# The decays' running sums of a gated delta-rule kernel by DMA from device memory, with one GpSimd select, in place of TensorE's products

## The chip, the cores and the metric

One Trainium2 chip, eight cores. The same program runs on all eight, each on its own share of the rows, and no core talks to another while it runs. The metric is the device time of the slowest core in microseconds; lower is better. One execution of the kernel was profiled, and the profile shown is that of core 5, the slowest. TensorE appears in it as PE (weight loads as PEld), VectorE as DVE, ScalarE as ACT, GpSimd as POOL and SyncE, which issues most DMAs, as SP.

## What is computed

A layer of linear attention with gates (the gated delta rule), a residual with layer norm, a mixture of experts, and another residual with layer norm. What matters here is the first part. For each of 32 value heads, in order of time:

```python
beta = sigmoid(b)
g = -exp(A_log) * softplus(a + dt_bias)
def step(S, inp):
    qt, kt, vt, gt, bt = inp
    S = S * exp(gt)
    delta = (vt - kt @ S) * bt
    S = S + outer(kt, delta)
    return S, qt @ S
```

The kernel works on blocks of 128 rows (a chunk). Inside a chunk it needs, for each pair of rows j and i with j at or before i, the decay between them: exp(g[j+1] + ... + g[i]) times beta[j], and zero for i before j. With G the running sum of g over the chunk this is exp(G[i] - G[j] + log beta[j]). That table of 128 x 128 per chunk and value head is called `decay` in the kernel.

## The kernel before

**Stages.** `build_prepare` loads the rows and the first weights, makes constants (`upto`, `after`, masks), computes log beta and g for all chunks, and from them the tables that the rest reads: `tab_c` (exponentials of the running and total sums of g), `tab_b` (log beta) and `tab_g` (g itself, as a high and a low part). `build_attention` runs the 16 key heads. `build_moe` runs eight experts. A phase ends with a barrier of all engines.

**Groups.** A group g is one key head and one kind (PRE, the 512 rows that only build the state, or OWN, the 512 rows whose output this core gives). There are 32 groups; each has 4 chunks of 2 value heads, so 8 units of 128 x 128.

**Order.** Every engine runs a list written out by hand: `FIRST`, then `ORDER` for each round 3 to 14 (two groups a round), then `LAST`. A name such as `D_1/0:0` is a part, the kind of its group and how many rounds it lags. An engine does its list in order, so a part that waits holds up all behind it on that engine. The parts that matter here:

- `S_0`, `S_1` (`spread_decays`, L1608 to L1618, GpSimd): a select writes `spread`, the values g[m] kept where i is at or after m, for half of the units, high and low part, 1024 values a partition. It waits until TensorE has read the `spread` of the half before.
- `D_0`, `D_1` on TensorE (`decay_sums`, L951 to L963): three products into the bank `front`, one of 16-bit type that adds -30000 below the diagonal (L960) and two of `spread` (L962), 512 columns each. They wait for the select and for the reader of `front` before them. The bank `front` is also used by `B_kk`, `B_qk` and `B_t2`.
- `D_0`, `D_1` on ScalarE (`decays`, L1238 to L1252): four exponentials of 128 x 128 from `front`, with `tab_b` as bias, into `decay` (one buffer). They wait for the products and for the readers of the last group's `decay`.
- `D_1` on GpSimd (`last_decays`): copies the last column into `last_decay`, which the key scalings (`L_key`, `F_key`) need.
- `B_kk` and `B_qk` on VectorE (L1425): multiply the key and query products with `decay` into `b_t` and `m_t`. GpSimd's `B_kk` (L1629) sets the diagonal, `B_round` the first pairs.
- `B_q0` to `B_q5` and `B_x0` to `B_x5`: the six levels of the inverse. At each, TensorE's product (L1001) goes to VectorE (L1452, masks it; ScalarE L1291 at the last two), then to TensorE (L1013, L1019), then to ScalarE (L1271, L1276), and its result to TensorE's next L1001.
- `L_...` and `F_...`: the chunk by chunk recurrences of both kinds (products at L1034 and L1045 on TensorE, sums on VectorE, copies on ScalarE).
- `A_...`: projections (L660), the convolution (three taps on VectorE, L1390), and transposes (L934, L947). `W_0` to `W_3`, `W_z`: the next head's weights are rounded on ScalarE (L1159) and split on GpSimd (L1590).

**SyncE's queue.** It issues, in a list of its own, the weight loads of the heads (`load_weights`, L857) and `w_o` (L861). A weight load waits until GpSimd has split the weights in that buffer (`w_lo`), a load of `w_o` until the output product of two heads before is done.

**Fillers.** `keep_clock` issues transposes of a constant at the places in `CLOCK_FILL`, 22 of them ahead of `A_t0/0`, for TensorE's clock. They come before that part's own wait.

## Time and profile before

| | |
|---|---|
| median of 3 runs | 1156.53 us |
| the three runs | 1156.53, 1271.2, 1142.13 us |
| span of the profiled execution, core 5 | 1141.1 us |
| spans of the eight cores in it | 1134.1 to 1141.1 us |
| mean granted TensorE clock of core 5 | 0.987 |
| busy: PE, DVE, ACT, POOL | 1100.0, 882.5, 878.5, 629.8 us |
| packets moved by DMA, core 5 | 33.10 MB |

The span is from the first to the last instruction of the slowest core. The profiled execution's own time isn't given separately; the fastest run, 1142.13 us, is 1.0 us above this span. Busy time is that in which an engine worked on an instruction; PE's matmuls overlap, and their ends are modelled, so that a PE shown as busy may still hide short waits. In a timeline each line has the start in us, the length in us, engine, line, operation, the tiles out and in, and in brackets the idle time ahead of it with what ended it.

### The profile page before, as it was taken

Reading aid. Unit: us, or ns where it says so; the run is one execution under the profiler, and the core shown is the slowest. Engines: PE = TensorE matmul, PEld = TensorE weight load, DVE = VectorE, ACT = ScalarE, POOL = GpSimd, SP = SyncE. Lnnn points to the kernel's source line nnn. Section 1 sums busy time; section 2 is a strip of 40 time slices with the busy share of each in tenths; the row PEclk is TensorE's granted clock in tenths of the full one; section 3 lists DMA queues with packets and bytes.
Section 4 is the critical chain, followed back from the end, with each engine's and each line's share of the span. In section 5 each row is a group of like instructions: output and inputs, shape, how many; then the busy total and the mean of one; then the engine's idle time right before and its main releaser. Section 6 shows DMA issues by size and latency. Waiting matters only on the chain. (4 is left out here: it accounts for less than half of the span.)

```text
span 1141.1 us, 30124 instructions; the slowest of 8 cores (1134.1 to 1141.1 us)
## 1 busy us (share of the span) xinstructions
PE 1100.0 (96%) x10633; PEld 977.6 (86%) x10633; DVE 882.5 (77%) x1957; ACT 878.5 (77%) x2369; POOL 629.8 (55%) x695
## 2 busy tenths in 40 slices
PE   8799999999999999999999999999999998799997
PEld 8677888989898989898988889898988887688887
DVE  2778889898989898989888988888888864444445
ACT  3399898989898989898989898998988863244441
POOL 3245456565655555555656565656555542278762
PEclk8899999999999999999999999999999999999999
DMA  2100000000000000000000000001000020133200
GB/s 73 47 6 20 16 6 18 27 20 21 20 20 20 25 16 25 16 24 16 25 16 26 15 25 16 25 15 30 11 11 12 10 76 1 50 117 125 98 1 19
DMA packets 38561, 33.10 MB, mean 29 GB/s; under 512 B 5264, under 2 KB 34192, under 8 KB 38416
## 3 DMA queue, kind: packets, MB, share of 16 engines
q1 hardware_dynamic: 37440, 31.08, 9.0%
q8 instruction: 89, 1.46, 0.5%
q14 instruction: 56, 0.46, 0.1%
q10 hardware_dynamic: 976, 0.10, 0.1%
HBM read 30.65 MB, written 0.52 MB: 27 GB/s over the span
## 5 line engine op out<-in xcount | busy, mean ns | idle before, releaser
L1390 DVE SCALAR_TENSOR_TENSOR at_conv<-bank,conv_w,at_conv 128x511 f32<-128x511 f32 x336 | 250.0, 744 | 5.0 <-ACT at_tail L1182 1.6
L660 PE MATMUL bank<-x_s,w_s 128*128 128x512 f32 (+1 forms) x768 | 197.0, 390 | 0.9 <-PEq L328 0.9
L660 PEld LDWEIGHTS bank<-x_s,w_s 128*128 128x128 f32 x768 | 131.9, 190 | 22.0 <-issue 1.1
L1614 POOL TENSOR_SCALAR_AFFINE_SELECT at_spread<-tab_g 128x1024 fp32r<-128x1024 f32 x64 | 76.1, 1188 | 61.3 <-PE bank L962 47.5
L1452 DVE TENSOR_TENSOR at_x_l<-bank,level_mask 128x512 f16<-128x512 f32 x128 | 88.0, 687 | 26.0 <-PE bank L1001 25.1
L1045 PE MATMUL bank<-at_resid_r,at_inv_t 128*128 128x128 f32 x512 | 104.7, 290 | 3.2 <-ACT at_resid_r L1301 1.6
L1271 ACT ACTIVATE at_inv<-bank 128x512 f16<-128x512 f32 x160 | 97.5, 610 | 11.7 <-PE bank L1019 9.6
L1629 POOL TENSOR_SCALAR_AFFINE_SELECT at_b_t<-at_b_t 128x1024 f32<-128x1024 f32 x32 | 40.0, 1251 | 117.3 <-DVE at_b_t L1425 117.3
L1653 POOL TENSOR_TENSOR at_k_dec<-at_k_tok,at_last_decay 128x256 f32<-128x256 f32 x112 | 68.4, 613 | 65.4 <-PE bank L1045 65.2
L1276 ACT ACTIVATE at_inv_h<-bank 128x512 f16<-128x512 f32 x160 | 97.6, 610 | 0.0
L1178 ACT ACTIVATE at_conv<-bank,conv_w 128x512 f32<-128x512 f32 x112 | 79.1, 706 | 19.8 <-PE bank L660 14.1
L1045 PEld LDWEIGHTS bank<-at_resid_r,at_inv_t 128*128 128x128 f32 x512 | 81.2, 190 | 13.1 <-DVE at_resid_r L1488 4.6
L1045 PE MATMUL bank<-at_w_val,at_b_t 128*128 128x128 f32 x512 | 81.4, 286 | 2.4 <-DVE at_o_tok L1527 1.5
L1001 PEld LDWEIGHTS bank<-at_inv,at_b_h 128*128 128x128 f16 x1536 | 62.5, 98 | 23.9 <-issue 9.9
L1401 DVE SCALAR_TENSOR_TENSOR at_silu<-at_silu,at_conv 128x512 f32<-128x512 f32 x112 | 79.9, 724 | 2.5 <-ACT at_silu L1191 2.4
L1013 PE MATMUL bank<-at_inv_h,at_x_l 128*128 128x64 f16 x1536 | 77.7, 193 | 3.0 <-DVE at_x_l L1452 2.6
L1497 DVE TENSOR_TENSOR at_w_val<-at_w_val,bank 128x256 f32<-128x256 f32 x128 | 53.5, 418 | 34.4 <-PE bank L1045 32.0
L1001 PE MATMUL bank<-at_inv,at_b_h 128*128 128x64 f16 x1536 | 77.4, 193 | 2.0 <-ACT at_inv L1262 1.2
L1637 POOL TENSOR_TENSOR at_inv_h<-at_b_t,pair_mask 128x1024 f16<-128x1024 f32 x32 | 77.5, 2423 | 2.5
L1788 PE MATMUL bank<-moe_xT,moe_w_s 128*128 128x512 f32 x336 | 77.7, 390 | 0.1
L1249 ACT ACTIVATE at_decay<-bank,tab_b 128x128 f32<-128x128 f32 x256 | 75.1, 409 | 2.6 <-PE bank L962 2.3
L1045 PE MATMUL bank<-at_w_val,at_k_dec 128*128 128x128 f32 x448 | 74.7, 289 | 2.4 <-DVE at_w_val L1497 0.8
(200 smaller groups left out, 3100.3 us busy)
## 6 DMA issues: line engine op xcount, KB each, us to landing
w_raw<-in_w_proj SPq DMA_DIRECT2D x60, 128.0 KB, 2.5
moe_w_raw<-in_w SPq DMA_DIRECT2D x14, 512.0 KB, 5.3
at_w_o<-in_w_out SPq DMA_DIRECT2D x16, 256.0 KB, 3.3
w_raw<-in_w_proj SPq DMA_DIRECT2D x15, 256.0 KB, 3.1
moe_wo_raw<-in_wo SPq DMA_DIRECT2D x7, 512.0 KB, 6.4
w_raw_first<-in_w SPq DMA_DIRECT2D x2, 512.0 KB, 5.9
w_raw<-in_w_proj SPq DMA_DIRECT2D x1, 768.0 KB, 10.4
pre_x_pre<-in_x SPq DMA_DIRECT2D x1, 512.0 KB, 4.4
```

The costliest lines, as they stand in the source:

```text
L660: last = nc.tensor.matmul(out, w_s[:, a, kt, j * P:(j + 1) * P], x_s[:, b, kt, cols], start=(n == 0), stop=(n == KT * 3 - 1))
L1001: last = mm(bank_b[0][:, u * P // 2:(u + 1) * P // 2], b_h[:, g % 2, u, :], even_blocks(inv[:, g % 2, u, :], s), start=True, stop=True)
L1013: last = mm(bank_b[1][:, u * P // 2:(u + 1) * P // 2], x_l[l][:, u, :], odd_blocks(inv_h[:, g % 2, u, :], s), start=True, stop=True)
L1045: last = mm(c_bank(name, on)[:, h * P:(h + 1) * P], lhs_of(on, h), rhs[:, on.kind, h, :], start=True, stop=True)
L1178: last = copy(conv[:, j % 2], bank[:], ACT.Copy, scale=conv_w[:, g // KINDS, tap:tap + 1])
L1271: copy(even_blocks(inv[:, g % 2], s), bank_b[0][:].rearrange(shaped, u=UNITS, s=s), ACT.Copy).then_inc(inv_ready[l].sem, 1)
L1276: copy(odd_blocks(new, s), bank_b[1][:].rearrange(shaped, u=UNITS, s=s), ACT.Copy).then_inc(inv_t_ready[l].sem, 1)
L1390: tap = nc.vector.scalar_tensor_tensor(rows, ahead, weight, rows, ALU.mult, ALU.add)
L1401: nc.vector.scalar_tensor_tensor(silu[:, j % 2], silu[:, j % 2], 1.0, conv[:, j % 2], ALU.add, ALU.mult).then_inc(silu_done[j], 1)
L1452: nc.vector.tensor_tensor(even_blocks(x_l[l][:], s), bank_b[0][:].rearrange("p (u k s) -> p u k s", u=UNITS, s=s), mask.to_broadcast([P, U ...
L1637: nc.gpsimd.tensor_tensor(inv_h[:, g % 2], b_t[:, g % SLOTS], consts["pair_mask"][:].unsqueeze(1).to_broadcast([P, UNITS, P]), ALU.mult).t ...
L1788: last = mm(psum[2 * (m % 2) + w][:], w_of(e, a, w, kt)[:, m * P:(m + 1) * P], xT[:, x, kt, :], start=(n == 0), stop=(n == 3 * KT - 1))
```

## The change

The running sums G, which `build_prepare` had already computed for `tab_c`, are copied out of PSUM (`g_sums`), transposed on TensorE so that a chunk's 128 sums lie in one row (`g_rows`), and written to a tensor in device memory (`g_store`, 128 KB). For each group, SyncE then loads the rows of its 8 units into `decay` with a source that repeats over the 128 partitions (512 KB in packets of 1 KB). One select on GpSimd fills the places below the diagonal with -1e9, and ScalarE takes the exponentials in place. `tab_b` now holds log beta minus G. The two selects into `spread`, the three products of each `D_0` and `D_1` on TensorE, `tab_g`, the constants `after`, `after_r` and `below` go. `decay` has two buffers. The lists lose TensorE's `D_0` and `D_1` and GpSimd's `S_1`; the other entries and the fillers stay.

```diff
-CONST_STEPS = 9 + 6 + 4 * MASK_LEVELS
+DECAY_SLOTS = 2
+CONST_STEPS = 8 + 5 + 4 * MASK_LEVELS
@@ ORDER, FIRST, LAST: the list "tensor" loses every D_0 and D_1, the list "gpsimd" every S_1
-FRONT_BANK_USES = ["D_0", "D_1", "B_kk", "B_qk", "B_t2"]
+FRONT_BANK_USES = ["B_kk", "B_qk", "B_t2"]
-BEFORE_FIRST = -30000.0
+BEFORE_FIRST = -1e9
@@ build_prepare, sync
+            sp.wait_ge(rows_copied, 1)
+            sp.dma_start(g_store.rearrange("k c h i -> (c h) k i"), g_rows[:]).then_inc(g_stored, 16)
@@ build_prepare, scalar
-            for q in range(2):
-                src = by_head(psum[6 + q][:, 0:NCHUNK * HV].rearrange("p (c h) -> p c h", h=HV))
-                copy(tab_c[:, q].rearrange("p k c h -> p c k h"), src, ACT.Exp).then_inc(decay_exp, 1)
+            totals = psum[7][:, 0:NCHUNK * HV].rearrange("p (c h) -> p c h", h=HV)
+            for q, sums in ((1, totals), (0, g_sums[:])):
+                if q == 0:
+                    act.wait_ge(g_copied, 1)
+                copy(tab_c[:, q].rearrange("p k c h -> p c k h"), by_head(sums), ACT.Exp).then_inc(decay_exp, 1)
@@ build_prepare, tensor
+            pe.wait_ge(g_copied, 1)
+            for kind in range(KINDS):
+                last = nc.tensor.transpose(psum[5][:, kind * P:(kind + 1) * P],
+                                           g_sums[:, kind * CH:(kind + 1) * CH, :].rearrange("p c h -> p (c h)"),
+                                           consts["ident"][:])
+            last.then_inc(g_turned, 1)
+            keep_clock(2)
@@ build_prepare, vector
-            then(v.tensor_copy(g_hi[:], g_all[:]))
-            then(v.tensor_tensor(g_lo[:], g_all[:], g_hi[:].bitcast(F32), ALU.subtract))
-            v.tensor_copy(tab_b[:].rearrange("p k c h -> p c k h"), by_head(beta_all[:]))
-            for q, src in enumerate((g_hi[:].bitcast(F32), g_lo[:].bitcast(F32))):
-                for c in range(2):
-                    v.tensor_copy(tab_g[:, :, :, q, c, :].rearrange("p k m h -> p m k h"),
-                                  src[:, c::2, :].rearrange("p m (k h) -> p m k h", h=REP))
+            dve.wait_ge(sums_done, 1)
+            sums = psum[6][:, 0:NCHUNK * HV].rearrange("p (c h) -> p c h", h=HV)
+            v.tensor_copy(g_sums[:], sums).then_inc(g_copied, 1)
+            dve.wait_ge(g_copied, 1)
+            v.tensor_tensor(tab_b[:].rearrange("p k c h -> p c k h"), by_head(beta_all[:]), by_head(g_sums[:]),
+                            ALU.subtract)
+            dve.wait_ge(g_turned, 1)
+            v.tensor_copy(g_rows[:].rearrange("p k i -> p (k i)"), psum[5][:, 0:KINDS * P]).then_inc(rows_copied, 1)
@@ build_attention, sync
+            def load_decay(g):
+                wait(sp, kk_scaled, g - DECAY_SLOTS + 1)
+                wait(sp, m_ready, (g - DECAY_SLOTS + 1) // KINDS)
+                wait(sp, last_ready, g - DECAY_SLOTS + 1)
+                head, kind = g // KINDS, g % KINDS
+                rows = g_store[kind, :, head * REP:(head + 1) * REP, :].rearrange("c h i -> c (h i)")
+                sp.dma_start(decay[:, g % DECAY_SLOTS].rearrange("p (c h) i -> p c (h i)", h=REP),
+                             rows.unsqueeze(0).to_broadcast([P, CH, REP * P])).then_inc(decay_loaded[g % DECAY_SLOTS], 16)
+            sp.wait_ge(g_stored, 16)
+            load_decay(0)
             load_weights(1, range(PROJ))
+            load_decay(1)
             load_weights(1, [ZP])
             load_w_o(0)
             load_w_o(1)
+            load_decay(2)
             load_weights(2, range(PROJ))
+            for g in range(3, 6):
+                load_decay(g)
             load_weights(3, range(PROJ))
             for head in range(2, HK):
+                if head + 1 < HK:
+                    load_decay(2 * head + 2)
+                    load_decay(2 * head + 3)
                 if head + 2 < HK:
                     load_weights(head + 2, range(PROJ))
                 load_weights(head, [ZP])
                 load_w_o(head)
@@ build_attention, tensor
-            def decay_sums(p):
-
-                def emit(g):
-                    wait(pe, g_spread[p], g + 1)
...
-                    mm(out, consts["ident_h"][:], below[:], start=True, stop=False)
-                    for i in range(2):
-                        last = mm(out, after_r[:], spread[:, i], start=False, stop=(i == 1))
-                    last.then_inc(decay_sum[p], 1)
@@ build_attention, scalar, decays(p)
-                    wait(act, decay_sum[p], g + 1)
-
-                    wait(act, kk_scaled, g)
-                    wait(act, m_ready, g // KINDS)
-                    wait(act, last_ready, g)
+                    wait(act, decay_masked, g + 1)
                     for i in range(HALF):
...
-                        last = copy(decay[:, u, :], front[:, i * P:(i + 1) * P], ACT.Exp,
-                                    bias=tab_b[:, g // KINDS, c, u % REP:u % REP + 1])
+                        rows = decay[:, g % DECAY_SLOTS, u, :]
+                        last = copy(rows, rows, ACT.Exp, bias=tab_b[:, g // KINDS, c, u % REP:u % REP + 1])
@@ build_attention, vector
-            nc.vector.tensor_copy(after_r[:], consts["after"][:]).then_inc(after_rounded, 1)
-            nc.vector.tensor_scalar(below[:], consts["after"][:].unsqueeze(1).to_broadcast([P, HALF, P]),
-                                    BEFORE_FIRST, None, ALU.mult).then_inc(below_made, 1)
@@ build_attention, gpsimd
-            def spread_decays(p):
...
+            def mask_decays(g):
+
+                wait(pool, decay_loaded[g % DECAY_SLOTS], (g // DECAY_SLOTS + 1) * 16)
+                sums = decay[:, g % DECAY_SLOTS]
+                nc.gpsimd.affine_select(out=sums, in_=sums, compare_op=ALU.is_ge, fill=before_first, base=0,
+                                        pattern=[[0, UNITS], [1, P]], channel_multiplier=-1).then_inc(decay_masked, 1)
```

## Rows read from the trace of the kernel before

**Rows 1.** Windows: length, then busy time of PE, PEld, DVE, ACT, POOL; clock.

```profile
34.80:160.00 125.20, 114.50 (x1175) 96.42 (x1175) 103.72 (x205) 100.53 (x270) 56.75 (x66) 0.96 0.07 21
160.00:840.00 680.00, 676.61 (x7200) 608.54 (x7197) 596.65 (x1339) 615.83 (x1742) 403.89 (x466) 1.00 0.07 20
...
392.14:447.90 55.76, 55.54 (x596) 49.99 (x592) 49.05 (x111) 50.54 (x143) 33.08 (x38) 1.00 0.08 21
```

**Rows 2.** Groups by line, PE and ACT: count, busy us, mean ns.

```profile
L960 PE MATMUL bank<-at_below,ident_h 128*128 128x512 f16 x64 | 24.9, 389 | 0.4 <-ACT at_decay L1249 0.2 <-POOL at_spread L1614 0.2
...
L1301 ACT ACTIVATE at_resid_r<-at_resid 128x256 fp32r<-128x256 f32 x124 | 51.9, 419 | 11.5 <-DVE at_resid L1473 11.4
L1309 ACT ACTIVATE at_w_val<-bank 128x256 f32<-128x256 f32 x128 | 49.7, 388 | 26.4 <-PE bank L1045 25.3
```

**Rows 3.** Timeline of PE, one round from 400 us on.

```profile
413.79 0.42 PE L1045 MATMUL bank<-at_resid_r,at_inv_t 128*128 128x128 f32 x2
414.05 0.39 PE L960 MATMUL bank<-at_below,ident_h 128*128 128x512 f16 x1
...
414.74 0.60 PE L1082 MATMUL bank<-ident,at_o_tok 128*128 128x128 f32 x4
...
421.82 0.51 PE L1045 MATMUL bank<-at_resid_r,at_inv_t 128*128 128x128 f32 x2
...
442.83 0.40 PE L1001 MATMUL bank<-at_inv,at_b_h 128*128 128x64 f16 x8
...
447.63 0.40 PE L1019 MATMUL bank<-at_x_l,at_inv_h 128*128 128x64 f16 x8
...
452.83 0.41 PE L1001 MATMUL bank<-at_inv,at_b_h 128*128 128x64 f16 x8
```

**Rows 4.** Timeline of VectorE in the same round.

```profile
410.33 1.21 DVE L1425 TENSOR_TENSOR at_m_t<-bank,at_decay 128x1024 f32<-128x1024 f32 x1
...
414.24 0.42 DVE L1497 TENSOR_TENSOR at_w_val<-at_w_val,bank 128x256 f32<-128x256 f32 x1
...
421.26 0.41 DVE L1488 TENSOR_TENSOR at_resid_r<-at_resid,bank 128x256 fp32r<-128x256 f32 x1
```

**Rows 5.** Timeline of ScalarE in the same round.

```profile
438.65 0.60 ACT L1236 ACTIVATE at_z_gate<-bank 128x512 f32<-128x512 f32 x1 [0.24 <-PE bank L923]
...
442.13 0.60 ACT L1271 ACTIVATE at_inv<-bank 128x512 f16<-128x512 f32 x1
...
448.07 0.67 ACT L1271 ACTIVATE at_inv<-bank 128x512 f16<-128x512 f32 x1
...
452.07 0.59 ACT L1271 ACTIVATE at_inv<-bank 128x512 f16<-128x512 f32 x1
```

**Rows 6.** Timeline of GpSimd: two rows of FIRST, two of the same round.

```profile
89.36 0.73 POOL L1590 TENSOR_TENSOR w_s<-w_raw,w_s 128x256 fp32r<-128x256 f32 x1
...
100.48 1.10 POOL L1629 TENSOR_SCALAR_AFFINE_SELECT at_b_t<-at_b_t 128x1024 f32<-128x1024 f32 x1 [3.20 <-DVE at_b_t L1425]
...
418.45 1.09 POOL L1614 TENSOR_SCALAR_AFFINE_SELECT at_spread<-tab_g 128x1024 fp32r<-128x1024 f32 x1 [0.54 <-PE bank L962]
...
429.45 1.10 POOL L1629 TENSOR_SCALAR_AFFINE_SELECT at_b_t<-at_b_t 128x1024 f32<-128x1024 f32 x1 [4.45 <-DVE at_b_t L1425]
```

**Rows 7.** The page's DMA issues: count, KB each, median us to landing.

```profile
moe_w_raw<-in_w SPq DMA_DIRECT2D x14, 512.0 KB, 5.3
...
out<-acc SPq DMA_DIRECT2D x4, 128.0 KB, 1.7
conv_w<-in_conv_w SPq DMA_DIRECT2D x1, 128.0 KB, 10.9
```

**Rows 8.** Timeline of the end of the prepare phase and the start of attention.

```profile
32.52 0.66 ACT L524 ACTIVATE tab_c<-bank 128x256 f32<-128x256 f32 x2 [3.46 <-PE bank L565]
...
39.12 0.63 ACT L1191 ACTIVATE at_silu<-at_conv 128x512 f32<-128x512 f32 x1
...
43.46 0.60 PE L934 MATMUL bank<-ident,at_silu 128*128 128x128 f32 x4
```

More of the change, by code:

```diff
@@ L85 @@
         B_t2/1:1 O_out/0:1 B_q0/1:1 F_sw0/0:0 B_qk/1:1 L_w01/0:0 B_x0/1:1 F_ks1/0:0 A_p2/0:0 B_q1/1:1 L_bw1/0:0
-        A_t0/0:0 B_x1/1:1 L_cw1/0:0 D_0/0:0 O_gt/1:1 B_q2/1:1 L_sw1/0:0 A_p3/0:0 F_w01/0:0 D_1/0:0 B_x2/1:1 O_qm0/0:0
+        A_t0/0:0 B_x1/1:1 L_cw1/0:0  O_gt/1:1 B_q2/1:1 L_sw1/0:0 A_p3/0:0 F_w01/0:0  B_x2/1:1 O_qm0/0:0
         A_t3/1:1 A_b0/0:0 F_bw1/0:0 B_q3/1:1 L_ks0/1:0 F_cw1/0:0 A_p0/1:0 F_sw1/0:0 L_w00/1:0 B_x3/1:1 A_t2/0:0
@@ L434, in _ @@
             n = IDENT_STEPS
-            for name, value in (("ident_h", 0.0), ("upto", 1.0), ("after", 1.0), ("ones", 1.0),
+            for name, value in (("ident_h", 0.0), ("upto", 1.0), ("ones", 1.0),
                                 ("pair_mask", 0.0), ("minus_half", -0.5),
@@ L450, in _ @@
             select(consts["upto"][:], ALU.is_ge, 0.0, 0, [[1, P]], -1)
-            select(consts["after"][:], ALU.is_gt, 0.0, 0, [[-1, P]], 1)
             select(consts["pair_mask"][:], ALU.not_equal, 1.0, 0, [[-1, P]], 1)
@@ L1422, in gate_z, with scaled_products @@
                                                ALU.add, ALU.mult).then_inc(z_ready, 1)
-            def scaled_products(out, bank):
+            def scaled_products(out, bank, g):
                 return nc.vector.tensor_tensor(
@@ L1441, in query_matrix @@
                 wait(dve, o_done, reused(g // KINDS))
-                scaled_products(m_t[:, g // KINDS % 2], front).then_inc(m_ready, 1)
+                scaled_products(m_t[:, g // KINDS % 2], front, g).then_inc(m_ready, 1)
             def mask_level(l):
```

106 lines of the change are left out of this document (45 added, 61 removed).

## The prediction

> **What bounds the kernel now.** I read the page's head first (the span in the table above), then windows by stage [rows 1]. In the middle of the attention phase, 160 to 840 us, TensorE is busy 676.6 of 680 us, ScalarE 615.8 and VectorE 596.7. So TensorE sets the pace, but the two others have only 9 and 12% left. A round of two groups repeats every 55.8 us: the window 392.14 to 447.90 holds 55.5 us of PE, 50.5 of ACT, 49.1 of DVE and 33.1 of POOL. The page alone would say: take work off TensorE and the time falls. Since all lists are fixed, the next question is where in the round the work comes off, and whether the others could follow there. For that I read the timelines of one round [rows 3 to 5], one engine beside the other.
>
> **What goes from TensorE.** The bank's first product appears 64 times [rows 2]. One of these places: the three products begin at 414.05 and the next work on PE begins at 414.74 [rows 3], so a place costs 0.69 us of TensorE (the three rows' own lengths overlap and would say more). 64 x 0.69 = 44.2 us in all; 48 places lie in the twelve regular rounds (4 x 0.69 = 2.76 us a round), 11 in the first list, 5 in the last.
>
> **How much of it comes back in a round.** I look for paths from a PE row ahead of a place to a PE row behind it that run over another engine. If such a path is tight, taking PE work out between its ends moves nothing.
> - Places D_0/0:0 and D_1/0:0 (414.05 and, by the list, behind the next L660 and L1045). PE's product at 413.79 releases VectorE's row at 414.24. From there VectorE works without a gap (a mask, two sets of three taps, a state update, a normalisation, an output sum) to its row at 421.26, which ends at 421.67; PE uses that at 421.82 [rows 3, 4]. What is left over is 0.15 us, and part of that is the signal. Both places lie between 413.79 and 421.82. So of 1.38 us at most about 0.10 comes back.
> - Place D_0/1:0, after 438.65. ScalarE's row at 438.65 waited 0.24 us for PE. From there it works with no gap over 0.12 us to the row at 442.13, which ends at 442.73, and PE uses that at 442.83 [rows 3, 5]. At most about 0.15 of 0.69.
> - Place D_1/1:1, about 448.4. PE's product at 447.63 releases ScalarE's row at 448.07; ScalarE is then busy to the end of the row at 452.07, at 452.66, and PE uses that at 452.83 [rows 3, 5]. At most about 0.15 of 0.69.
>
> None of the three paths contains work that the change removes, and the lists of VectorE and ScalarE stay. Together they let a round shrink by at most 0.40 us of 2.76. I take 0.35: 12 x 0.35 = 4.2, rounded to 4 us. The lower end is nothing, the upper end, if these paths themselves got shorter, is 12 x 2.76 = 33 us. From the first and last lists 16 x 0.69 = 11 us go. There TensorE is busy 114.5 of 125.2 us, fillers included, and the others 80 to 83% [rows 1]; I take a quarter, 3 us (0 to 11).
>
> **ScalarE.** The exponentials read SBUF now. The nearest rows: 128x256 from SBUF takes 419 ns, from PSUM 388 [rows 2], so 0 to 31 ns each. A round has 16 of them, so 0 to 0.5 us, and the four after 450 us lie on the path just named. Four follow each other with overlapping starts, which hides such a latency; I take 0, and keep 12 x 0.5 = 6 us for the range. The waits for `front` go too; they hid nothing.
>
> **GpSimd.** One select in place of two: from two of 1.09 us to one of about 1.10 in the same shape (L1629 [rows 6]). It saves some 35 us of an engine that bounds nothing. Worth nothing to the time, save that the inverse norms come a little sooner.
>
> **The new DMA and its wait.** 512 KB a group, 16 MB in all, beside 33 MB over the span; DMA engines are 8% busy in the round, the last column but one of [rows 1]. Landing: 5.3 us by the row with the same size, and for bounds 1.7 to 10.9 us [rows 7]. SyncE's list is in order, so each load's place counts. The load of group 2r+1 waits for VectorE's `m_t` of the same buffer, 410.33 + 1.21 = 411.5 [rows 3, 4]; it lands at 416.9. GpSimd reaches its place at about 418.45 [rows 6], earlier now by at most 2 us. A stall of 0 to 1.5 us therefore. Behind it stand the split W_z, the last column, one key scaling (some 2.3 us), and then the diagonal at 429.45, for which GpSimd waited 4.45 us [rows 6]. So the load may take 429.4 - 2.3 - 1.1 - 411.6 = 14.4 us before anything moves. The load of group 2r has half a round to spare. The four weight loads of the next head stand behind these loads on SyncE and start at 411.6 too, later than before; in ScalarE's list the first of them, W_0/1:0, stands some 15 us further on. The cost is 0; if that cover goes, every us beyond 14.4 costs a us a round.
>
> In the first list the load of group 3 stands behind the weights of head 2, which wait for GpSimd's split at 89.36 to 90.09. It lands near 97, the select is late by some 6 us, and two or three parts go behind it; the diagonal at 100.48, with 3.20 us idle ahead of it [rows 6], takes that up. I charge 1 us (0 to 5).
>
> **The start.** Behind the last sums, which ScalarE used at 32.52 [rows 8], now stand a copy, two transposes, a copy, a store to device memory (1.7 us by the 128 KB row), the load of group 0 (5.3 us), the select (1.1), and four exponentials: 32.5 + 1.4 for the four on chip, + 1.7 + 0.4 + 5.3 + 1.1 + 1.3 = 43.7. ScalarE's list has `A_s0/0` right behind, which ran at 39.12 [rows 8], so +4.6 us. TensorE's `A_t0/0` ran at 43.46, held by 22 fillers, while its input had been ready 3.0 us before (39.12 + 0.63, and 0.7 on VectorE). So 1.6 us show, and 0.4 for the longer phase: 2 us. With landings of 1.7 or 10.9 us it is 0 to 8.
>
> By the Trainium skill (DMA: Bandwidth & Descriptors, "Anatomy of one DMA") a transfer costs a fixed 2.0 us or so and its bytes over 436 GB/s; that was fitted on the GpSimd path, and for 512 KB it makes an estimate of 3.2 us. The row of this trace has 5.3, and the row decides. By the page the start would cost next to nothing, and the sum would be 2 us lower.
>
> **Clock.** In 34.8 to 160 us PE was 91% busy at a granted clock of 0.96, and 1.00 at 99.5% [rows 1]. I expect it to stay at the upper level of 2.4 GHz in the rounds, with PE near 95%.
>
> **Sum.** The span of 1141.1 and the 1.0 us by which the fastest run lies above it give 1142.1. Less 4, less 3, plus 1, plus 2: 1138 us. The median of the runs shown is 14 us above 1142.1, so the range must reach there. Alone, this case has 1125 to 1150.
>
> **Rivals.**
> 1. *The freed time comes back.* For it: PE is full 99.5% of the time, and ACT waits in total some 5 us a round, mostly for PE. Against: the three tight paths. It needs them to shorten, for example because GpSimd, with one select less, gives the norms sooner and VectorE's queue closes up. Half of 44 us: 1142 - 22 + 3 = 1123; nearly all: 1142 - 44 + 3 = 1101.
> 2. *The loads land late.* 128 partitions read the same 4 KB, and eight cores do so at once. If a load takes over 14.4 us, GpSimd's select of group 2r+1 holds the diagonal and so the inverse. At 18 us that is 3.6 us a round, 12 x 3.6 = 43 us, plus some 12 at the start: 1138 + 55 = 1193. Against it: 5.3 us for 512 KB, and no issue took over 10.9 [rows 7].
> 3. *ScalarE pays for SBUF.* +31 ns on each exponential on tight paths takes back all that the rounds gave: 1138 + 6 = 1144. No change by any measure.
>
> **Chances.** 0.60 for my forecast, 0.20 for rival 1 (0.17 of it under the 2% mark), 0.10 for rival 2, 0.10 for rival 3. A measurement of this kernel can tell about 2%, here 23 us. Faster by over 2%: 0.18; within 2%: 0.72; slower: 0.10. The range: half of rival 1 down to 1112, and up to 1162 for a run that lies as the median before did.
>
> **What would show it.** PE's busy share in the middle falls to some 95%, with new idle time ahead of L1001 (ended by ACT `at_inv`) and L1045 (ended by DVE `at_resid_r`); ACT and DVE keep their busy time a round, and a round lasts 55.4 us instead of 55.8. The `decay` issue lands in 4 to 7 us, the select waits under 2 us. `A_t0/0` begins near 45.5 us. I am wrong if a round lasts under 54.5 us, or if ACT's share rises with it above 93%, or if the select waits over 5 us a round.

## The result and the profile after

| | before | after |
|---|---|---|
| median of 4 runs | 1157.07 us | 1186.62 us |
| lowest of them | 1142.13 us | 1186.05 us |
| span of the profiled execution | 1141.1 us | 1184.3 us |

The ratio is 1.036, with a 95% interval of 1.023 to 1.049: the change makes the kernel slower by 3.6%. In some executions one die or both run at a lower granted clock and take longer; the ratios and all times of later runs are of the others, by which the kernel before takes 1142.1 to 1142.7 us.

First the windows of after (core 6) and one of before (core 5), with the columns of [rows 1]; the last three are the clock, the share of the DMA engines that is busy, and GB/s. The first line is of before, the others of after.

```profile
34.80:50.00 15.20, 13.16 (x73) 10.89 (x74) 9.96 (x18) 7.37 (x26) 4.76 (x6) 0.78 0.32 88
...
34.80:50.00 15.20, 4.79 (x22) 4.55 (x22) 2.24 (x3) 0.51 (x2) 0.00 (x0) 0.63 0.94 34
34.80:160.00 125.20, 88.98 (x861) 74.84 (x862) 79.79 (x153) 79.30 (x208) 39.73 (x47) 0.86 0.49 37
160.00:840.00 680.00, 646.52 (x6845) 574.04 (x6844) 593.22 (x1301) 603.66 (x1682) 362.11 (x424) 0.99 0.20 38
394.45:451.02 56.57, 54.48 (x580) 48.44 (x580) 49.87 (x111) 51.11 (x143) 30.72 (x36) 1.00 0.18 39
```

TensorE is busy 89.0 us of the stretch where it had 114.5 [rows 1], far more than the 11 us of removed products would take off. And in 34.8 to 50 us the DMA engines are busy 94% of the time and move only 34 GB/s. The rounds tell a second thing: a round lasts 56.57 us, not 55.76 [rows 1], with TensorE at 54.5 us. Where each part arises is read best from one instruction that every round has, the start of `at_m_t` on VectorE (the one at 410.33 in [rows 4]):

| start of `at_m_t`, us | before | after |
|---|---|---|
| round 3 | 187.25 | 223.81 |
| eleven rounds later | 801.02 | 847.04 |
| per round | 55.80 | 56.66 |

So 36.6 us arise ahead of round 3 and 9.5 us in eleven rounds; 3 us come back at the end (the spans differ by 43.2). These are two questions. The table is of the slowest core; the other seven reach round 3 of after at 204.5 to 216.8 us (before: 182.5 to 186.7) and have nearly the same round, 56.56 to 56.65 us.

The page's groups and issues of after, then GpSimd's and ScalarE's timelines from the start of the attention phase:

```profile
L1618 POOL TENSOR_SCALAR_AFFINE_SELECT at_decay<-at_decay 128x1024 f32<-128x1024 f32 x32 | 36.6, 1142 | 107.5 <-DMA at_decay<-g_store 107.5
...
at_decay<-g_store SPq DMA_DIRECT2D x32, 512.0 KB, 8.8
```

```profile
51.64 1.09 POOL L1618 TENSOR_SCALAR_AFFINE_SELECT at_decay<-at_decay 128x1024 f32<-128x1024 f32 x1 [30.42 <-DMA at_decay<-g_store]
...
65.62 1.09 POOL L1618 TENSOR_SCALAR_AFFINE_SELECT at_decay<-at_decay 128x1024 f32<-128x1024 f32 x1 [6.40 <-DMA at_decay<-g_store]
```

```profile
52.77 1.28 ACT L1259 ACTIVATE at_decay<-at_decay,tab_b 128x128 f32<-128x128 f32 x4 [17.46 <-POOL at_decay L1618]
53.95 0.61 ACT L1204 ACTIVATE at_silu<-at_conv 128x512 f32<-128x512 f32 x1
```

The first load was issued at 33.86 us, and its select starts at 51.64: 17.8 us for what I had put at 5.3. All of ScalarE's list stands behind it; `at_silu` runs at 53.95 us where it ran at 39.12 [rows 8], and TensorE has next to nothing meanwhile (4.8 us of the window, before 13.2), and its granted clock falls to 0.63 there, most of it at the lower level of 1.2 GHz; before it was 0.78. A load takes 7.7 us at the least, 8.8 in the median and 21.0 at the most.

### The profile page after: what moved, and what is told of

It reads as the page before. It is cut to its first block and busy times, and to the rows that moved or that the text cites. A ratio compares the mean times of both kernels' runs of the same rounds, so it can differ in the third digit from the quotient of the medians.

```text
span 1184.3 us, 29585 instructions; the slowest of 8 cores (1167.4 to 1184.3 us)
## 1 busy us (share of the span) xinstructions
PE 1083.8 (92%) x10445; PEld 956.6 (81%) x10445; DVE 895.2 (76%) x1951; ACT 888.3 (75%) x2369; POOL 595.7 (50%) x661
## 5 line engine op out<-in xcount | busy, mean ns | idle before, releaser
L673 PE MATMUL bank<-x_s,w_s 128*128 128x512 f32 (+1 forms) x768 | 199.8, 394 | 8.0 <-DVE at_conv L1399 6.9
L1410 DVE SCALAR_TENSOR_TENSOR at_silu<-at_silu,at_conv 128x512 f32<-128x512 f32 x112 | 85.2, 771 | 18.6 <-ACT at_silu L1204 18.4
L1259 ACT ACTIVATE at_decay<-at_decay,tab_b 128x128 f32<-128x128 f32 x256 | 84.2, 439 | 17.8 <-POOL at_decay L1618 17.5
L1059 PE MATMUL bank<-at_w_val,at_b_t 128*128 128x128 f32 x512 | 83.3, 289 | 10.4 <-issue 4.5
L1618 POOL TENSOR_SCALAR_AFFINE_SELECT at_decay<-at_decay 128x1024 f32<-128x1024 f32 x32 | 36.6, 1142 | 107.5 <-DMA at_decay<-g_store 107.5
L1015 PE MATMUL bank<-at_inv,at_b_h 128*128 128x64 f16 x1536 | 78.0, 194 | 13.6 <-ACT at_inv L1280 11.0
L963 PE MATMUL bank<-ident,at_silu 128*128 128x128 f32 x448 | 71.1, 283 | 16.3 <-DVE at_silu L1410 15.8
L1506 DVE TENSOR_TENSOR at_w_val<-at_w_val,bank 128x256 f32<-128x256 f32 x128 | 53.5, 418 | 37.2 <-PE bank L1059 34.8
L1059 PEld LDWEIGHTS bank<-at_w_val,at_b_t 128*128 128x128 f32 x512 | 68.3, 193 | 15.5 <-ACT at_w_val L1318 9.4
L1059 PE MATMUL bank<-at_w_val,at_k_dec 128*128 128x128 f32 x448 | 75.1, 291 | 4.0 <-DVE at_w_val L1506 1.8
## 6 DMA issues: line engine op xcount, KB each, us to landing
w_raw<-in_w_proj SPq DMA_DIRECT2D x1, 768.0 KB, 10.4
```

Of the source, the lines that this page charges most:

```text
L673: last = nc.tensor.matmul(out, w_s[:, a, kt, j * P:(j + 1) * P], x_s[:, b, kt, cols], start=(n == 0), stop=(n == KT * 3 - 1))
L1015: last = mm(bank_b[0][:, u * P // 2:(u + 1) * P // 2], b_h[:, g % 2, u, :], even_blocks(inv[:, g % 2, u, :], s), start=True, stop=True)
L1059: last = mm(c_bank(name, on)[:, h * P:(h + 1) * P], lhs_of(on, h), rhs[:, on.kind, h, :], start=True, stop=True)
L1259: last = copy(rows, rows, ACT.Exp, bias=tab_b[:, g // KINDS, c, u % REP:u % REP + 1])
L1410: nc.vector.scalar_tensor_tensor(silu[:, j % 2], silu[:, j % 2], 1.0, conv[:, j % 2], ALU.add, ALU.mult).then_inc(silu_done[j], 1)
```

## Experiments on the late loads

"Per round" is always the mean over eleven rounds of `at_m_t`, unless said otherwise. Ratios are against the kernel before, with the 95% interval.

**Other data, same size (e1).** Each load reads 512 KB that differ from partition to partition. `tab_b` is log beta alone, and the masked sums are weights, not the sums of g.

```diff
-rows = g_store[kind, :, head * REP:(head + 1) * REP, :].rearrange("c h i -> c (h i)")
+rows = d["w_proj"][head].rearrange("p k (c i) -> p k c i", i=REP * P)   # two loads of 256 KB
```

> The changed kernel, but each decay load takes its 512 KB, in packets of the same 1 KB, from the projection weights, where every partition has bytes of its own (two issues of 256 KB). The values are then not the decays, and the bias table keeps log beta alone, so that the exponentials stay finite; the work is the same. Theory A (the loads are slow because 128 partitions and eight cores read the same 4 KB): a load lands in about 5 us from the first group on, the select of group 0 starts near 40 us in place of 51.6, the 30 us of waits for loads in the first list go, and the time falls by 30 us or so against the changed kernel, to about 1155. Rival B (what costs is 512 KB in 1 KB packets beside the weight loads in one queue, wherever they come from): landing stays at 13 to 21 us in the first list and near 8.7 us in the rounds, and the time stays near 1186.

1155.0 us, 1.012 (1.010 to 1.014). The loads land in 3.5 us, `at_m_t` of round 3 starts at 190.2 us, and a round lasts 56.54. So 32 of the 44 us between the medians (1186.6 and 1142.1) come from where the loads read, in packets of the same 1 KB; the round keeps 0.74 us of its 0.86. The weight loads issued behind them are the same, so they alone are not the cause.

**Other data for the first six groups only (e10).**

```diff
+if g < 6:
+    ...the loads of the experiment above...
+    return
```

> The kernel after, with the first six groups loaded from distinct data (two loads of 256 KB each) and groups 6 to 31 from g_store as before. If the whole loss by late landings arises in the first list, where all cores load at once (m_t of round 3 at 223.8 us, against 190.2 with distinct loads throughout), the kernel takes 1154 to 1160 us, the same as with distinct loads throughout (1155.2), and the late loads land in 8 us without harm. If the rounds pay as well, or the first rounds come into step and their loads land in 15 us and more, 1165 to 1200. Left out: tab_b is log beta alone, and the first six groups' sums are weights.

1172.3 us, 1.029 (1.018 to 1.041): neither case. The first list is cured (`at_m_t` of round 3 between 182.6 and 190.0 us on the eight cores), but the loads from `g_store` that follow are slow again on most cores. The same answer for two cores, each with its span:

```profile
core 1 of [0, 1, 2, 3, 4, 5, 6, 7], span 1142.8 us
...
DMA to landing us min/median/max: 7.6/8.3/10.3
```

```profile
core 5 of [0, 1, 2, 3, 4, 5, 6, 7], span 1170.6 us
...
DMA to landing us min/median/max: 8.6/12.6/16.8
```

The eight cores side by side say more than two. Here are two loads, the first from `g_store` in this run (group 6), and that of group 5 in the kernel after, each with the time of its issue and from there to its landing:

| core | 0 | 1 | 2 | 3 | 4 | 5 | 6 | 7 |
|---|---|---|---|---|---|---|---|---|
| e10, issued, us | 150.0 | 143.3 | 144.6 | 147.3 | 144.2 | 145.0 | 148.1 | 148.4 |
| landing, us | 8.5 | 8.3 | 13.4 | 12.8 | 14.0 | 14.0 | 14.9 | 14.6 |
| after, issued, us | 152.6 | 161.3 | 156.3 | 163.9 | 154.9 | 162.4 | 162.1 | 162.3 |
| landing, us | 8.7 | 8.4 | 8.1 | 8.4 | 8.5 | 8.3 | 14.4 | 14.4 |

Read the cores in pairs, 0 and 1, 2 and 3, 4 and 5, 6 and 7. Where two of a pair issue within 3 us of each other, the load takes 12.8 to 14.9 us; where they are 6 us or more apart, 8.1 to 8.7. Cores of other pairs don't matter: in the kernel after, core 5 issues 0.3 us behind core 6 and lands in 8.3 us. Core 1 stays some 7 us ahead of core 0, its loads land in 8.3 us in the median, and its span is 1142.8. Core 5 stays within 4 us of core 4 for several rounds, and its loads take 12.6. So repeated reads seem to slow each other between the two cores of a pair, though each core reads a tensor of its own. Times count from each core's own first instruction, no trace shows whether the cores begin together, and no run sets their offsets by hand: this is read from the pattern and isn't shown by an experiment. In the kernel after, the cores of each pair come out of the slow first list at a distance (their loads near 400 us are issued at 401.0 and 410.9, 405.5 and 413.5, 405.0 and 412.5, 421.2 and 410.1), and the rounds are spared.

**The same bytes in packets of 4 KB (e11).** All results stay. The eight rows of a group lie one behind the other in `g_store`, with one more copy on VectorE to order them.

```diff
-g_store = nc.dram_tensor("g_store", (KINDS, CH, HV, P), ...)
+g_store = nc.dram_tensor("g_store", (KINDS, HK, CH, REP, P), ...)
-rows = g_store[kind, :, head * REP:(head + 1) * REP, :].rearrange("c h i -> c (h i)")
-sp.dma_start(..., rows.unsqueeze(0).to_broadcast([P, CH, REP * P]))
+rows = g_store[kind, head].rearrange("c h i -> (c h i)")
+sp.dma_start(..., rows.unsqueeze(0).to_broadcast([P, UNITS * P]))
```

> The kernel after with all its results, but the eight rows of a group lie one behind the other in g_store, so a load is 128 packets of 4 KB and not 512 of 1 KB. The same 4 KB are still read 128 times by each core. If a repeated read costs by the packet, the landing falls from 8.8 us (median) to 3 to 5, m_t of round 3 comes near 192 to 200 us and the kernel takes 1154 to 1165 us. If it costs by the byte from one place, the landing stays at 7 to 9 us in the rounds and 14 to 21 in the first list, and the kernel at 1180 to 1190.

1155.7 us, 1.014 (1.003 to 1.024), within a microsecond of distinct data. Its issue and its first windows (the second is a longer stretch of rounds):

```profile
34.80:50.00 15.20, 10.30 (x52) 8.59 (x52) 8.06 (x14) 6.36 (x24) 3.86 (x5) 0.66 0.76 157
300.00:700.00 400.00, 384.97 (x4073) 342.23 (x4072) 352.72 (x777) 361.56 (x1000) 220.06 (x256) 1.00 0.13 39
```

```profile
at_decay<-g_store SPq DMA_DIRECT2D x32, 512.0 KB, 4.3
```

Still 128 reads of the same 4 KB, and the landing is 4.3 us, not 8.8; the DMA engines move 157 GB/s at the start, not 34. Here the repeated source costs by the packet, not by the byte, and four times fewer packets are enough. `at_m_t` of round 3: 192.9 us; round 56.60. TensorE's first transposes of `at_silu` run at 44.65 us. With loads in time the start costs 1.2 us there (43.46 before, [rows 8]), where I had put 2.

**Three other ways out** (all results stay):

```diff
+16 copies of g_store; partition p reads copy p // 8             (e4)
-load from g_store
+8 loads of 64 KB from g_rows, one partition of SBUF each         (e5)
-DECAY_SLOTS = 2
+DECAY_SLOTS = 3, and the first list's loads ahead of the weights (e6)
```

> The changed kernel with 16 copies of the sums in device memory (16 stores of 128 KB), and 8 partitions reading each copy; a group's load is four issues of 128 KB. The output is the reference's. Theory A (one address read by all): loads land in 5 to 7 us, the first list loses its long waits except for the start, where 2 MB of stores cost up to 8 us; 1155 to 1165. Rival B (queue and packets): landing as in the changed kernel, and the time above it by the stores, near 1195.

> The changed kernel with each group's load as eight issues of 64 KB straight out of g_rows in SBUF, one row of 512 bytes read by all 128 partitions. The output is the reference's. If the slow part is device memory serving one small region again and again, a group lands in 5 to 8 us and the time falls to 1155 to 1165. If any single source is as slow (one partition of SBUF read 128 times), or the packets of 512 bytes cost more, landing stays over 12 us and the time is at or above 1186.

> The changed kernel with three decay buffers in place of two, and in SyncE's first list the loads of groups 1, 3, 4 and 5 moved ahead of the weight loads that they stood behind. The loads stay as slow. If what costs is where the select waits for a late load, the waits for groups 1, 3 and 4 (6, 17 and 7 us) go, that of group 0 (30 us from the phase's start, some 12 more than a fast load would give) stays: 1160 to 1170. If the slow loads hurt by themselves (DMA engines kept from the weight loads), the time stays within 5 us of 1186.

Copies: 1165.4 us, 1.020 (1.018 to 1.022). The loads are fast (2.7 us each of 128 KB, round 56.67) in packets of the same 1 KB, so fewer readers of one row help as longer packets do. But sixteen stores stand ahead of the first load, which is issued at 38.4 to 43.0 us and not at 30.4 to 34.0. `at_m_t` of round 3 starts at 196.0 to 204.5 us on seven cores, and at 210.9 on the profiled one, whose mean clock was 0.962. From SBUF: 1271.5 us, 1.114 (1.112 to 1.116), 8.8 us for each 64 KB and some 63 us a round. A single partition as source, in packets of 512 bytes, is worse than device memory; which of the two makes it so isn't separated. Three buffers: 1247.7 and 1263.8 us, two executions and so no interval. Round 3 does come earlier, at 206.3 us, but on every core both loads of a round are now issued together: they land in 15.7 us in the median and 30 at the most. Late in the run the first of such two takes some 9 us and the second 15, so a core's own two loads share as well. More room to wait made the wait longer.

## Experiments on the longer round

**Only the exponentials' source (e3).** The kernel before, its exponentials read a constant in SBUF and not `front`; the decays are then not those of g.

```diff
-last = copy(decay[:, u, :], front[:, i * P:(i + 1) * P], ACT.Exp,
+last = copy(decay[:, u, :], consts["upto"][:], ACT.Exp,
```

> The kernel before, with the exponentials reading a constant in SBUF in place of the bank of PSUM (the products are still made and waited for, their values are not used). If the longer exponentials of the changed kernel (1.28 to 1.38 us a set of four in place of 1.14 to 1.22) are what makes its round 56.6 us in place of 55.8, this round is 56.3 to 56.6 us, and the kernel about 10 us slower than before. If the round comes from the loads or from the missing products, it stays at 55.8 and the time at the kernel before's.

1147.0 us, 1.004 (1.003 to 1.006). The four of a set take as long as in after (84.0 us in all, before 75.1), and a round 56.17, so 0.37 us more, just under the 56.3 to 56.6 expected.

**The same, with TensorE's products cut (e2b)** to one of 8 columns, so the masks and decays mean nothing. The cut alone, with the exponentials still reading `front`, gave no time.

```diff
-mm(out, consts["ident_h"][:], below[:], start=True, stop=False)
-for i in range(2):
-    last = mm(out, after_r[:], spread[:, i], start=False, stop=(i == 1))
+mm(out[:, 0, 0:8], consts["ident_h"][:], below[:, 0, 0:8], start=True, stop=True)
```

> The kernel before with its exponentials reading a constant in SBUF, as in the run of that name, and now also with the three 512-column products of each of the 64 places cut to one product of 8 columns; all waits and lists stay. The decays' sums are left out. Against that run (round 56.17 us, 1147 us) only TensorE's work falls, by some 2.4 us a round. My paths over VectorE and ScalarE say a round falls by 0.4 us at most, the kernel by 3 to 8 us. The rival, that TensorE sets the pace, says 2.4 us a round and 35 to 40 us in all.

1160.8 us, 1.015 (1.013 to 1.017), and 57.05 us a round: TensorE is busy 54.6 us of a round in place of 55.8, and the round takes 0.88 us *more* than in the run above. No theory of mine had that. The cause stands in VectorE's groups. A gate is L1401 (`at_silu`, 128x512), an end tap L1390 (1 to 3 columns from `at_tail`); both read two tiles in SBUF. Here are a tap of the kernel before, and then taps and gate of after with what GpSimd does beside them:

```profile
450.06 0.21 DVE L1390 SCALAR_TENSOR_TENSOR at_conv<-at_tail,conv_w,at_conv 128x1 f32<-128x1 f32 x1
```

```profile
425.14 0.95 DVE L1410 SCALAR_TENSOR_TENSOR at_silu<-at_silu,at_conv 128x512 f32<-128x512 f32 x1
...
434.46 0.52 DVE L1399 SCALAR_TENSOR_TENSOR at_conv<-at_tail,conv_w,at_conv 128x1 f32<-128x1 f32 x1
...
436.35 0.62 DVE L1399 SCALAR_TENSOR_TENSOR at_conv<-at_tail,conv_w,at_conv 128x3 f32<-128x3 f32 x1
```

```profile
424.93 0.61 POOL L1653 TENSOR_TENSOR at_k_dec<-at_k_tok,at_last_decay 128x256 f32<-128x256 f32 x1
...
434.35 0.61 POOL L1653 TENSOR_TENSOR at_k_dec<-at_k_tok,at_last_decay 128x256 f32<-128x256 f32 x1 [2.47 <-PE bank L1059]
...
436.23 0.72 POOL L1596 TENSOR_TENSOR w_s<-w_raw,w_s 128x256 fp32r<-128x256 f32 x1
```

The taps end with GpSimd's operation: 434.98 against 434.96, and 436.97 against 436.95. A tap then takes two to three times its 0.21 us. The same groups over 300 to 700 us, first of before, then of after (behind the bar: busy us, mean ns, idle):

```profile
L1401 DVE SCALAR_TENSOR_TENSOR at_silu<-at_silu,at_conv 128x512 f32<-128x512 f32 x50 | 33.8, 687 | 0.0
L1390 DVE SCALAR_TENSOR_TENSOR at_conv<-at_tail,conv_w,at_conv 128x2 f32<-128x2 f32 x28 | 6.0, 215 | 0.0
L1390 DVE SCALAR_TENSOR_TENSOR at_conv<-at_tail,conv_w,at_conv 128x3 f32<-128x3 f32 x28 | 6.0, 213 | 0.0
L1390 DVE SCALAR_TENSOR_TENSOR at_conv<-at_tail,conv_w,at_conv 128x1 f32<-128x1 f32 x28 | 5.9, 211 | 0.0
```

```profile
L1410 DVE SCALAR_TENSOR_TENSOR at_silu<-at_silu,at_conv 128x512 f32<-128x512 f32 x49 | 35.3, 733 | 0.0
L1399 DVE SCALAR_TENSOR_TENSOR at_conv<-at_tail,conv_w,at_conv 128x3 f32<-128x3 f32 x28 | 8.8, 315 | 0.0
L1399 DVE SCALAR_TENSOR_TENSOR at_conv<-at_tail,conv_w,at_conv 128x1 f32<-128x1 f32 x28 | 8.4, 299 | 0.0
L1399 DVE SCALAR_TENSOR_TENSOR at_conv<-at_tail,conv_w,at_conv 128x2 f32<-128x2 f32 x28 | 5.8, 208 | 0.0
```

A round has seven gates and four taps of each length. The Trainium skill states this (SBUF — State Buffer, "Who interferes with whom"): a VectorE instruction with two inputs in SBUF contends with a GpSimd instruction that reads SBUF. By that rule the trace agrees, with 0.52 and 0.62 us beside 0.21.

**TensorE busy again at the D places (e8),** on the kernel with distinct loads. Five transposes of a constant, no wait for GpSimd.

```diff
+mine["D_0"] = mine["D_1"] = fill_in      # 5 x transpose(front[:, 0:P], ident, ident)
```

> On the kernel with loads from distinct data (1155.2 us; 56.54 us a round): at the 62 places of D_0 and D_1 from group 1 on, TensorE does five transposes of a constant into the bank front (some 0.7 us, as long as the three products were), with no wait for GpSimd. Theory A (the round is held by VectorE and ScalarE, and got longer because parts of VectorE with two inputs in SBUF meet GpSimd's products, which TensorE's pace had kept apart): the round comes back near 56.2, the end taps from at_tail to some 0.21 us and the gates at_silu to 0.69 us, and the kernel takes 1146 to 1152 us although TensorE has 44 us more work. Theory B (TensorE's work still counts as soon as it is there): the round grows to 57.5 or more, and the kernel to 1165 or more. Left out: the masked sums are not those of g (the loaded data are weights, tab_b is log beta alone).

1153.4 us, 1.007 (1.002 to 1.013); a round 56.61 us. Both cases fail: the taps stay long (0.33 and 0.28 us), and four fillers of 0.73 us (0.57 from the start of one to the start of the next work) cost 0.07 us a round (TensorE's busy time goes from 54.5 to 55.9 us). That is the clearest figure for what such work is worth in a round, in a kernel whose round is already 56.54 us.

**GpSimd's two operations with one input (e9),** on the same kernel. Left out: the decay to the chunk's end in the key scaling and the low part of the weights.

```diff
-nc.gpsimd.tensor_tensor(k_dec[:, on.kind], k_tok[...], decays..., ALU.mult)
+nc.gpsimd.tensor_scalar(k_dec[:, on.kind], k_tok[...], 0.05, None, ALU.mult)
-nc.gpsimd.tensor_tensor(w_s[:, 1, :, w_cols(j)], w_raw[...], w_s[:, 0, ...], ALU.subtract)
+nc.gpsimd.tensor_scalar(w_s[:, 1, :, w_cols(j)], w_raw[...], 1e-4, None, ALU.mult)
```

> On the same kernel with distinct loads: GpSimd's key scaling at_k_dec and its split of the weights w_s read one tile and multiply by a constant, in place of two tiles. The order of all lists stays. Theory A (the taps and gates of VectorE are stretched by GpSimd's operations with two inputs beside them): end taps back to 0.21 us from 0.30, gates at_silu back to 0.69 from 0.72, VectorE some 1.0 us a round less busy, and the round at 55.6 to 56.2 us instead of 56.54: 1144 to 1150 us. Theory B (the stretch comes from any work of GpSimd, or is not on the path): taps still near 0.30 us, or short taps with the round still at 56.5, 1153 to 1157 us. Left out: the decay to the chunk's end in the key scaling (a constant 0.05 stands there), the low part of the weights, and the true sums of g.

1149.8 us, 1.008 (1.003 to 1.013). The taps come back to 0.23, 0.21 and 0.21 us, and the round to 56.02: 0.52 us less, though GpSimd is busy 242 us of 400 and not 218. This one ties the stretched taps to the round. The key scaling takes 0.85 us in this form and not 0.61, so the places move too; where it still meets a tap, at 398.41 us, the tap at 398.51 takes 0.31 us only.

**GpSimd's select given back (e12, e13),** on the version with 4 KB packets, alone and with TensorE's fillers and the old waits. All results stay.

```diff
+"S_1": spare_select       # the old places; affine_select of 1024 values into a spare tile
+wait(pool, filled[0], g)  # e13 only, with the five transposes at D_0 and D_1 (filled)
```

> The version with 4 KB packets (1155.7 us, 56.6 us a round), and GpSimd does a second select of 1.1 us, into a tile that nobody reads, at the places where S_1 stood; all results stay. Theory A (the parts of VectorE with two inputs in SBUF are stretched because GpSimd's list got shorter and its products now stand beside them): end taps from 0.32 and 0.30 us back to 0.21 to 0.25, gates to 0.69, the round at 56.0 to 56.3 us, and 1148 to 1152 us, although GpSimd has 35 us more work. Theory B (the longer round comes only from the exponentials, or GpSimd's list isn't what sets the meeting): round 56.5 or more, 1154 to 1160 us.

> The same with TensorE's five transposes at every D place as well, and with the waits as before: S_1 waits for the filler at D_0 of its group, S_0 for that at D_1 of the group before. So GpSimd is held by TensorE at the places where it was held before the change. Theory A': GpSimd's place beside VectorE was set by those waits, so taps come to 0.21 us and gates to 0.69, and the round to 56.2, that of the kernel with exponentials from SBUF alone: 1147 to 1151 us. If the spare select alone (the run beside this one) leaves the taps long and this one doesn't, it was the waits and not the length of the list. If both leave them long: the place is set by something else, and the round stays at 56.5 or grows by the fillers.

Alone: 1167.5 us, 1.022 (1.021 to 1.024), and 57.28 us a round. The taps stay, and the gates go to 0.85 us from 0.72. With the waits: 1155.0 us, 1.011 (1.009 to 1.013), 56.50 a round; the gates are back at 0.69 exactly, the taps are not (0.33, 0.32). The fillers without the waits had left the gates at 0.72 (e8), so it was GpSimd's waits for TensorE's products that had kept its work clear of the gates. What had kept it clear of the taps isn't found: the tap at 401.38 still meets a key scaling at 401.41 there, while in the kernel before it ran 0.46 us ahead.

**One entry moved (e15).** The split of the weights beside which the third tap was slow goes behind `B_round`.

```diff
-... D_1/1:1 W_2/1:1 B_x4/0:1 B_kk/1:1  B_round/1:1 W_3/1:1 ...
+... D_1/1:1 B_x4/0:1 B_kk/1:1  B_round/1:1 W_2/1:1 W_3/1:1 ...
```

> The version with 4 KB packets, with one entry of GpSimd's list moved: W_2/1:1 stands behind B_round/1:1. So the split of the weights at 404.6 us, beside which the end tap at 404.7 took 0.63 us, comes at 415 us. All results stay. Theory A (the stretched taps are on the path): that tap at 0.21 us, the round 0.3 to 0.4 us shorter, near 56.2, and 1150 to 1152 us. Theory B (it hits something else there, or the taps have slack): 1154 to 1160 us.

1153.2 us, 1.010 (1.009 to 1.012); a round 56.44, 0.16 less. That tap is at 0.20 us, but the next one, now 0.4 us earlier, meets the cast behind it in some rounds:

```profile
402.77 0.67 DVE L1404 SCALAR_TENSOR_TENSOR at_conv<-at_tail,conv_w,at_conv 128x1 f32<-128x1 f32 x1
```

```profile
402.81 0.61 POOL L1650 CAST at_inv_t<-at_inv_h 128x512 fp32r<-128x512 f16 x1 [1.43 <-ACT at_inv_h L1290]
```

In others it doesn't, and so this one execution compares the two. Here are four of its rounds, each with its start and end, its length, and VectorE's busy time in the twelve end taps alone:

```profile
246.77:302.95 56.18, 2.81 (x12) 1.00 0.15 39
302.95:359.56 56.61, 3.27 (x12) 1.00 0.13 39
359.56:416.16 56.60, 3.28 (x12) 1.00 0.15 39
472.78:528.98 56.20, 2.82 (x12) 1.00 0.15 39
```

Where a tap is stretched by 0.46 us, the round is some 0.42 us longer, with nothing changed in the program. That is the strongest sign that the stretched taps lie on the path. It also explains the small gain: on four of the other cores nearly all rounds are free of it, and they have 56.17 to 56.20 us a round.

The cast has one input. So it doesn't take two inputs on GpSimd's side; what the run with one input showed was another operation and other places. On VectorE's side two inputs in SBUF seem to matter: in the version with 4 KB packets a tap of 511 columns, which reads one of its tiles in PSUM, runs beside the same cast and keeps its 0.74 us:

```profile
405.79 0.74 DVE L1404 SCALAR_TENSOR_TENSOR at_conv<-bank,conv_w,at_conv 128x511 f32<-128x511 f32 x1
```

```profile
406.08 0.61 POOL L1650 CAST at_inv_t<-at_inv_h 128x512 fp32r<-128x512 f16 x1 [0.75 <-ACT at_inv_h L1290]
```

**Less ScalarE, more GpSimd (e7, e14).** GpSimd adds `tab_b`, and one exponential serves four units: first on the kernel after, then with 4 KB packets. All results stay.

```diff
+nc.gpsimd.tensor_tensor(sums, sums, bias.unsqueeze(2).to_broadcast([P, UNITS, P]), ALU.add)
-for i in range(HALF): ...four exponentials of 128x128, bias=tab_b...
+copy(rows, rows, ACT.Exp)   # 128x512
```

> The changed kernel, but GpSimd adds tab_b to the sums ahead of the select (one operation of 1024 values, some 2.4 us), and ScalarE then takes one exponential over four units in place of four: 0.6 us a set in place of 1.3, 2.8 us less of ScalarE a round. The output is the reference's. If ScalarE's longer exponentials on its tight stretches are what makes the round 56.6 us, and what kept TensorE's freed time from coming back, the round falls below the 55.8 of the kernel before, to 54.5 to 55.5, and the time by 12 to 25 us against the changed kernel. If VectorE's slower taps beside GpSimd are the cause, the added GpSimd work makes the round longer, 57 us or more.

> The version with 4 KB packets (1155.7 us; 56.6 us a round), with GpSimd adding tab_b (one tensor_tensor of 1.95 us a group, measured before with slow loads) and one exponential of 128x512 for four units (0.67 us in place of 1.3); all results stay. If ScalarE held the round: 2.5 us a round less of it, the round at 55 us or less and 1135 to 1145 us, faster than both kernels. If VectorE beside GpSimd holds it: the extra two-input operation stretches the gates (0.93 us in the earlier run, against 0.72), the round stays at 56.5 to 58 and the kernel at 1155 to 1175 us. The earlier run at 1219 us would then have been the slow loads for its larger part.

1209.9 us, 1.062 (1.057 to 1.066), with loads that land in 8.7 to 12.1 us in the median of each core; with 4 KB packets 1164.4 us, 1.019 (1.017 to 1.021), and 56.70 us a round. So some 45 us of the first were the loads. The second's longer window, beside that of the version it stands on, has ScalarE at 342.4 us and not 361.6, 2.6 us a round less, and VectorE at 355.6 and not 352.7:

```profile
300.00:700.00 400.00, 384.59 (x4068) 341.97 (x4067) 355.56 (x774) 342.36 (x916) 246.68 (x268) 1.00 0.12 39
```

The round is no shorter, with gates of 0.79 us. ScalarE alone doesn't hold the round. But the round grew less than its stretched operations suggest by the table below, so ScalarE's relief may have given something back; no run shows it apart.

The rounds beside what VectorE spends more on stretched gates (7 a round) and end taps (4 of each length) than the kernel before, from the mean durations in 300 to 700 us:

| kernel | round, us | over 55.80 | stretched, us a round |
|---|---|---|---|
| exponentials from SBUF (e3) | 56.17 | 0.37 | 0.0 |
| one input (e9) | 56.02 | 0.22 | 0.19 |
| select and waits (e13) | 56.50 | 0.70 | 0.90 |
| one entry moved (e15) | 56.44 | 0.64 | 0.93 |
| distinct data (e1) | 56.54 | 0.74 | 0.96 |
| fillers (e8) | 56.61 | 0.81 | 0.98 |
| 4 KB packets (e11) | 56.60 | 0.80 | 1.01 |
| after | 56.66 | 0.86 | 1.05 |
| products cut (e2b) | 57.05 | 1.25 | 1.36 |
| less ScalarE (e14) | 56.70 | 0.90 | 1.55 |
| spare select (e12) | 57.28 | 1.48 | 1.88 |

For after: 7 x (733 - 687) ns and 4 x (102 + 88 - 7) ns make 1.05 us. In eight of the eleven rows the round grows by 0.7 to 0.9 of what VectorE loses; e3, e9 and e14 don't fit. The exponentials' 0.37 doesn't add to it: e9 has the same exponentials and less. How the two share the path stays open. The loads themselves are no part of it: e3 and e2b have none, and e2b has one of the longest rounds.

## Why the prediction was wrong

- **What bounds the kernel, and what comes back in a round.** Right that taking work off TensorE would give next to nothing: 0.35 us of 2.76 was predicted, and e8 shows 0.07 for putting nearly as much back. TensorE at some 95% came true (646.5 of 680 us). Wrong was that a round would shrink. I held the three paths over VectorE and ScalarE for fixed lengths. They are so only while every engine beside them keeps its place; VectorE's gates and end taps grew by 1.05 us a round. The term "4 us gained in the rounds" measured 9.5 lost.
- **GpSimd, "worth nothing to the time".** This step failed for the rounds. Counting GpSimd's busy time as free leaves out where its operations stand. Both the select and its waits set that.
- **The load's landing: 5.3 us, bounds 1.7 to 10.9.** This step failed for the start. The rows of [rows 7] were all transfers of distinct data. I had the objection in hand, as rival 2, and gave it 0.10 by those same rows, which couldn't speak on it. Measured: 7.7 to 21.0 us. The select waited 26.7 us for its loads in 300 to 700 us, some 3.8 a round where I had expected under 2. That wait cost little, as the 14.4 us of cover said: with 4 KB packets it is 0.0 and the round 0.06 us shorter.
- **Rival 2.** Its mechanism was the right one, refined: by the packet, and worse where the two cores of a pair coincide, not all eight. Its place was wrong. It priced 43 us in the rounds, past a breaking point of 14.4 us, and 12 at the start, 1193 us. The rounds never reached that point (the loads there take 7.7 to 10.4 us), and the loads' 32 us lie nearly all in the first list, where nothing is ahead of the loads. That its time came near 1186.6 is luck.
- **The start, 2 us, and the first list, 1 less 3.** With loads in time (e11), the first transposes come 1.2 us later; round 3 comes 5.6 us later, where I expected no loss. That term was mis-sized even without the late loads, and what makes up the rest of the 5.6 us wasn't looked into.
- **ScalarE, "I take 0".** Mis-sized: the exponentials cost 0.37 us a round by themselves (e3), inside the 0 to 0.5 that I kept. Rival 3's 6 us was nearer, though it doesn't add to the rest.
- **The clock** stayed at 0.99 in the rounds, as I said; at the start it fell with TensorE idle, to 0.63 of full speed in a window where it had been 0.78.

None of the versions beats the kernel before; the best with all results is e15, at 1153.2 us, 1.0% slower. The change could be made nearly harmless, not useful.

## What to carry to other kernels

Price a transfer by a row with the same source pattern, not only the same bytes: a source that many partitions read again wants long packets, and a load with nothing ahead of it shows its whole landing. In a kernel whose lists are fixed by hand, ask of each operation taken off an idle engine which others it had kept apart. Follow one instruction that each round has; it separates a loss at the start from one in the rounds.

## What the runs showed of the hardware

- 512 KB read as 128 times the same 4 KB: in packets of 1 KB 7.7 us at the least, and 13.6 to 21.0 for the first five loads of core 6, where all cores load at about the same time of their own; in packets of 4 KB 4.3 us in the median. Distinct data in packets of 1 KB: 3.5 us for each of two loads of 256 KB. From one partition of SBUF in packets of 512 bytes: 8.8 us for each 64 KB. The Trainium skill's figure for a transfer (DMA: Bandwidth & Descriptors, "Anatomy of one DMA"), an estimate of 3.2 us for 512 KB by a fit on the GpSimd path, is near the fastest of these and half or less of the repeated reads in 1 KB.
- One load on eight cores of one execution, each reading its own tensor: 14.4 us on cores 6 and 7, which issued it 0.2 us apart, and 8.1 to 8.7 us on the others, whose pairs (0 and 1, 2 and 3, 4 and 5) were 7.5 us or more apart. That the pair is the reason is read from this pattern and that of e10.
- A VectorE operation of 1 to 3 columns with two inputs in SBUF took 0.52 to 0.67 us in place of 0.21 beside a GpSimd operation of 0.61 to 0.72 us (two inputs, or a cast with one), and ended with it; beside a GpSimd operation of 0.85 us with one input, a multiplication by a constant, it took 0.31.
- An exponential of 128x128 from SBUF: some 30 ns over one from PSUM (84 against 75 us for 256).
